# Attention scores computed twice, in both layouts, in a gated cross-attention and expert-layer kernel

### Which function is being tuned?

```python
# x, ctx: (16, 128, 128); 16 heads of 8; 8 experts of 64, 2 chosen; shared expert of 256
q = layernorm(x) @ Wq.T + bq ; k = ctx @ Wk.T + bk ; v = ctx @ Wv.T + bv      # split into heads
scores = einsum('bhqd,bhkd->bhqk', q, v) / sqrt(8)
scores = where(mask == 0, -1e9, scores)
attn = softmax(scores, axis=-1)
out = einsum('bhqk,bhkd->bhqd', attn, k)
x = x + tanh(g_xattn) * (merge_heads(out) @ Wo.T + bo)
h = layernorm(x)
cw = top-2 routing weights of sigmoid(h @ gate.T)       # better of 2 groups of 4, normalised, x 2.5
routed = einsum('tei,ehi,te->th', relu(h @ up.T)**2, down, cw)
shared = relu(h @ shared_up.T)**2 @ shared_down.T
return x + tanh(g_ffn) * (routed + shared)
```

### What was edited?

The scores are computed twice. The natural ones (queries on partitions) serve only the maxima. These are split into a high and a low bf16 part, transposed, and subtracted from transposed scores (keys on partitions) in PSUM, by 16 products of 128 columns for each batch. One exponential of 128x512 for each group then writes the transposed probabilities straight to where the sums over keys read them. The denominators come from a second set of products with a block of ones. Centring and the gate are folded into the output weights, so that one pair of products gives the centred, transposed x1 and another gives x1 with the router's logits. The layer norm of x is applied after the query projection. The expert features are ordered by place inside the expert, so that one transposed 128x128 tile of weights serves all four chunks. Identity and constants are made on the chip.

```diff
             def exponentials(j, g):
-
-                first = (j, g) == (0, 0)
-                if not first:
-                    act_e.wait_ge(s_max, GROUPS * j + g)
-                for i in range(IN_GROUP):
-                    h, row = g * IN_GROUP + i, i * GROUPS + g
-                    if first and i % HALF == 0:
-                        act_e.wait_ge(s_first_max, i // HALF + 1)
-                    act_e.activation(probs[:, j, g, i, :], first_ps(i // HALF, i % HALF, 1) if first else bank(j, g, i * P, P),
-                                     ACT.Exp, bias=neg_max[:, j, h:h + 1], accum_out=den[:, j, row:row + 1])\
-                        .then_inc(s_probs, 1)
-
-            def copy_probsT(j, g):
-                act_e.wait_ge(s_probsT_ps, GROUPS * j + g + 1)
-                act_e.activation(probsT[:, j, g, :, :].rearrange("p i q -> p (i q)"), bank(j, g), ACT.Copy)\
-                    .then_inc(s_probsT[j][g], 1)
-
-            def copy_inv_repT(j):
-                act_e.wait_ge(s_inv_repT_ps, j + 1)
-                act_e.activation(inv_repT[:, j, :], inv_repT_ps(j), ACT.Copy).then_inc(s_inv_repT, 1)
-
-            def copy_neg_cT(j):
-                act_e.wait_ge(s_neg_cT_ps, j + 1)
-                act_e.activation(neg_cT[:, j, :], neg_cT_ps(j), ACT.Copy).then_inc(s_neg_cT, 1)
+                act_e.wait_ge(s_second, GROUPS * j + g + 1)
+                act_e.activation(probsT[:, j, g, :, :].rearrange("p i q -> p (i q)"), bank(second(j, g)), ACT.Exp)\
+                    .then_inc(s_probs, 1)
+
...
+            def put_mask(j, g):
+                pe.matmul(first_ps(g), ident16[:, :], mask_add[:, j, :].unsqueeze(1).to_broadcast([P, IN_GROUP, P]),
                           start=True, stop=False)
 
...
+            def first_scores(j, g):
                 rows = slice(g * QUAD, (g + 1) * QUAD)
-                return pe.matmul(at, qT[rows, j, :], v_only[rows, j, heads, :], start=False, stop=True,
-                                 tile_position=(g * QUAD, 0))
-
...
-            def transpose_probs(j, g):
-                pe.wait_ge(s_probs, HEADS * j + (g + 1) * IN_GROUP)
+                pe.matmul(first_ps(g), qT[rows, j, :], v_only[rows, j, :, :], start=False, stop=True,
+                          tile_position=(g * QUAD, 0)).then_inc(s_first, 1)
+
+            def put_mask_T(j, g):
+                pe.matmul(bank(second(j, g)), mask_add[:, j, :], ident16[:, :].unsqueeze(1).to_broadcast([P, IN_GROUP, P]),
+                          start=True, stop=False)
+
+            def second_scores(j, g):
+                rows = slice(g * QUAD, (g + 1) * QUAD)
+                pe.matmul(bank(second(j, g)), vT[rows, j, :], q_only[rows, j, :, :], start=False, stop=False,
+                          tile_position=(g * QUAD, 0))
+
+            def subtract_max(j):
                 for i in range(IN_GROUP):
-                    last = pe.transpose(bank(j, g, i * P, P), probs[:, j, g, i, :], ident)
-                last.then_inc(s_probsT_ps, 1)
+                    for g in range(GROUPS):
+                        rows = slice(g * QUAD, (g + 1) * QUAD)
+                        part = pe.matmul(bank(second(j, g), i * P, P), head_rows[rows, i:i + 1].to_broadcast([QUAD, P]),
+                                         maxT[rows, j, :], start=False, stop=(i == IN_GROUP - 1), tile_position=(g * QUAD, 0))
+                        if i == IN_GROUP - 1:
+                            part.then_inc(s_second, 1)
+
+            def transpose_max(j):
+                pe.wait_ge(s_max16, j + 1)
+                pe.transpose(maxT_ps(j), max16[:, j, :], ident16[:, :]).then_inc(s_maxT_ps, 1)
 
             def sum_over_keys(j, g):
-
-                pe.wait_ge(s_probsT[j][g], 1)
-                at = GROUPS * j * BANK
+                pe.wait_ge(s_probs, GROUPS * j + g + 1)
+                at = sums_bank(j) * BANK
                 for i in range(IN_GROUP):
                     tile = (g * IN_GROUP + i) * QUAD
-                    last = pe.matmul(ps[i * QUAD:(i + 1) * QUAD, at:at + P], keys[:, j, tile:tile + QUAD],
-                                     probsT[:, j, g, i, :], start=(g == 0), stop=(g == GROUPS - 1), tile_position=(0, i * QUAD))
+                    pe.matmul(ps[i * QUAD:(i + 1) * QUAD, at:at + P], keys[:, j, tile:tile + QUAD],
+                              probsT[:, j, g, i, :], start=(g == 0), stop=False, tile_position=(0, i * QUAD),
+                              skip_group_check=True)
+                ones = ONES_AT - g * HEAD_DIM
+                for i in range(IN_GROUP):
+                    last = pe.matmul(ps[i * QUAD:(i + 1) * QUAD, at + P:at + 2 * P], ones_pad[:, ones:ones + QUAD],
+                                     probsT[:, j, g, i, :], start=False, stop=(g == GROUPS - 1), tile_position=(0, i * QUAD),
+                                     skip_group_check=True)
                 last.then_inc(s_sums, 1)
 
-            def transpose_inv(j):
-                pe.wait_ge(s_inv_rep, j + 1)
-                pe.transpose(inv_repT_ps(j), inv_rep[:, j, :], ident).then_inc(s_inv_repT_ps, 1)
+            def residual(j):
+                pe.wait_ge(s_xbT, 1)
+                pe.matmul(cT_ps(j), centre, xbT[:, j, :], start=True, stop=False)
+                pe.matmul(nat_ps(j), xbT[:, j, :], frame[:, P:], start=True, stop=False)
 
             def project_out(j):
-                pe.wait_ge(s_attnT, j + 1)
-                pe.matmul(wo_ps(j), attnT[:, j, :], ffn_c("wo"), start=True, stop=True).then_inc(s_wo, 1)
-
-            def transpose_neg_c(j):
-                pe.wait_ge(s_neg_c, j + 1)
-                pe.transpose(neg_cT_ps(j), neg_c[:, j, :], ident).then_inc(s_neg_cT_ps, 1)
-
-            def route(j):
-                pe.wait_ge(s_neg_cT, j + 1)
-                pe.matmul(logits_ps(j), neg_cT[:, j, :], ffn_c("gate"), start=True, stop=True).then_inc(s_logits, 1)
+                pe.wait_ge(s_attn, j + 1)
+                pe.matmul(cT_ps(j), wall[:, 0:P], attnT[:, j, :], start=False, stop=True).then_inc(s_cT_ps, 1)
+                pe.matmul(nat_ps(j), attnT[:, j, :], wall[:, P:], start=False, stop=True).then_inc(s_nat, 1)
 
...
+            def spread_weights(j):
+                pe.wait_ge(s_w, j + 1)
+                pe.transpose(weights_ps(j), w_rep[:, j, :, :].rearrange("p i e -> p (i e)"), ident).then_inc(s_weights, 1)
...
             pe.wait_ge(s_warm, 1)
             for _ in range(WARM_UP):
-                keep_busy(BANK)
+                pe.matmul(bank(0), warm[:, 0:P], warm[:, :], start=True, stop=True)
+            pe.wait_ge(s_ident, 1)
+            pe.wait_ge(s_x, 16)
+            for j in range(LOCAL):
+                last = pe.transpose(xT_ps[:, j * P:(j + 1) * P], x_sb[:, j, :], ident)
+            last.then_inc(s_xT_ps, 1)
             pe.wait_ge(s_ctx, 16)
-            project_values(0)
-            keep_busy(P)
+            pe.matmul(v_ps, ctx_c("wv"), ctx_c("ctx"), start=True, stop=True).then_inc(s_v_ps, 1)
             pe.wait_ge(s_q, 16)
-            transpose_xn(0)
-            project_values(1)
-            keep_busy(P)
-            project_queries(0)
-            pe.wait_ge(s_k, 16)
-            project_keys(0)
-            transpose_xn(1)
-            mask_first(0)
-            first_scores(0)
-            mask_first(1)
-            first_scores(1)
-            mask_group(0, 1)
-            scores(0, 1)
-            project_queries(1)
-            mask_group(0, 2)
-            scores(0, 2)
-            pe.wait_ge(s_probs, IN_GROUP)
-            project_keys(1)
-            transpose_probs(0, 0)
-            mask_group(0, 3)
-            scores(0, 3)
-            transpose_probs(0, 1)
-            mask_group(1, 0)
-            mask_group(1, 1)
-            scores(1, 0)
-            scores(1, 1)
-            transpose_probs(0, 2)
+            pe.wait_ge(s_centre, 1)
+            pe.matmul(wq_ps, centre, q_c("wq"), start=True, stop=True).then_inc(s_wq_ps, 1)
+            for j in range(LOCAL):
+                last = pe.matmul(k_ps[:, j * P:(j + 1) * P], ctx_c("ctx")[:, j * P:(j + 1) * P], ctx_c("wk"),
+                                 start=True, stop=True)
+            last.then_inc(s_k_ps, 1)
+            pe.wait_ge(s_xT, 1)
+            pe.wait_ge(s_wq, 1)
+            for j in range(LOCAL):
+                pe.matmul(qn_ps(j), xT[:, j, :], wq_c[:, :], start=True, stop=True).then_inc(s_qn_ps, 1)
+            pe.wait_ge(s_ident16, 1)
+            pe.wait_ge(s_mask[0], 1)
+            for g in range(GROUPS):
+                put_mask(0, g)
+            for j in range(LOCAL):
+                pe.wait_ge(s_qn, j + 1)
+                pe.transpose(qT_ps(j), qn[:, j, :], ident).then_inc(s_qT_ps, 1)
+            pe.wait_ge(s_v_only, 1)
+            pe.wait_ge(s_qT, 1)
+            for g in range(GROUPS):
+                first_scores(0, g)
+            pe.wait_ge(s_wo, 16)
+            pe.wait_ge(s_keys, 2)
```

(214 more changed lines are left out.)

519 lines of the change are left out of this document (187 added, 332 removed).

### What did one profiled run look like?

One profiled execution on the slowest core, in us unless ns is written; L12 is line 12 of the kernel. 1 busy time (PEld: TensorE's weight loads), 2 busy tenths in 40 slices (PEclk: granted clock), 3 DMA queues, 4 the chain that ended last, 5 costly groups with the idle time before them and its releaser, 6 DMA issues.

```text
span 51.8 us, 703 instructions; the slowest of 8 cores (50.4 to 51.9 us)
## 1 busy us (share of the span) xinstructions
PE 45.3 (87%) x214; PEld 24.7 (48%) x214; DVE 23.3 (45%) x84; ACT 22.2 (43%) x91; POOL 9.1 (18%) x24
## 2 busy tenths in 40 slices
PE   0998088999999999999999999999999896979900
PEld 0323065323340950730532650578975685959800
DVE  2004595320220290550780560552690399897720
ACT  0740034056076055190199092190243449997000
POOL 5401378900000000000000000000006016107500
PEclk9999996555555555555555555555559999999999
DMA  0199978500000000000000000000000000000011
GB/s 0 52 291 159 207 161 258 231 7 0 0 0 0 0 0 0 0 6 0 0 0 13 0 0 0 0 0 0 0 0 0 0 6 0 0 0 0 0 51 51
DMA packets 1587, 1.93 MB, mean 37 GB/s; under 512 B 304, under 2 KB 1328, under 8 KB 1584
## 3 DMA queue, kind: packets, MB, share of 16 engines
q1 hardware_dynamic: 1296, 1.51, 11.8%
q10 hardware_dynamic: 288, 0.39, 2.5%
HBM read 1.77 MB, written 0.13 MB: 37 GB/s over the span
## 4 chain that ended last, share of the span: by engine, by line
PE 68%; DMA 11%; DVE 7%; ACT 4%; SPq 3%; issue 2%; DVEq 0%
PE ps L428 28%; PE ps L459 15%; DMA ident_sb<-ident 11%; PE ps L421 8%; PE ps L468 7%; PE ps L515 4%; PE ps L478 2%; SPq L240 2%; ACT relu L341 1%; PE ps L416 1%; PE ps L408 1%; ACT w_rep L352 1%; PE ps L505 1%; PE ps L474 1%; PE ps L500 1%
## 5 line engine op out<-in xcount | busy, mean ns | idle before, releaser
L315 ACT ACTIVATE probs<-ps,neg_max 128x128 f32<-128x128 f32 x32 | 11.3, 369 | 12.3 <-DVE neg_max L636 9.8
L428 PE MATMUL ps<-v_only,qT 32*128 32x512 f32 (+1 forms) x18 | 14.9, 1042 | 0.0
L459 PEld LDWEIGHTS ps<-q_sb,probs 128*128 128x128 f32 x32 | 6.2, 222 | 6.4 <-ACT probs L315 3.4
L636 DVE TENSOR_REDUCE neg_max<-ps 128x4 f32<-128x512 f32 x7 | 4.7, 688 | 9.8 <-PE ps L428 9.8
L459 PE MATMUL ps<-q_sb,probs 128*128 128x128 f32 x32 | 8.6, 430 | 0.0
L315 ACT ACTIVATION_READ_ACCUMULATOR probs<-ps,neg_max 128x1 f32 x32 | 6.6, 207 | 0.0
L278 POOL TENSOR_TENSOR rstd<-var_eps,power 128x1 f32<-128x1 f32 x2 | 1.1, 558 | 31.2 <-DVE var_eps L604 31.2
L428 PEld LDWEIGHTS ps<-v_only,qT 32*128 32x128 f32 x18 | 4.0, 308 | 4.0 <-issue 4.0
L421 PE MATMUL ps<-mask_add,ident_sb 128*128 128x512 bf16 (+1 forms) x9 | 4.9, 572 | 0.2 <-DMA ident_sb<-ident 0.2
L642 DVE COPY probsT<-ps 128x512 f32<-128x512 f32 x6 | 4.1, 681 | 1.7 <-PE ps L459 1.7
L402 PE MATMUL ps<-warm 128*128 128x512 bf16 (+1 forms) x9 | 3.6, 539 | 1.2 <-DVE warm L773 1.2
(11 more groups left out here) (77 smaller groups left out, 50.1 us busy)
## 6 DMA issues: line engine op xcount, KB each, us to landing
ffn_sb<-ffn_w SPq DMA_DIRECT2D x1, 512.0 KB, 7.0
down_sb<-down_w SPq DMA_DIRECT2D x1, 384.0 KB, 7.5
ctx_sb<-ctx_w ACTq DMA_DIRECT2D x1, 192.0 KB, 3.6
k_sb<-k_w ACTq DMA_DIRECT2D x1, 192.0 KB, 4.3
q_sb<-q_w SPq DMA_DIRECT2D x1, 160.0 KB, 4.9
x_sb<-x SPq DMA_DIRECT2D x2, 64.0 KB, 3.7
mask_in<-masks SPq DMA_DIRECT2D x1, 128.0 KB, 4.6
out<-x SPq DMA_DIRECT2D x2, 64.0 KB, 1.6
```

Of the source, the lines that this page charges most:

```text
L315: act_e.activation(probs[:, j, g, i, :], first_ps(i // HALF, i % HALF, 1) if first else bank(j, g, i * P, P), ACT.Exp, bias=neg_max[:, j, ...
L428: return pe.matmul(at, qT[rows, j, :], v_only[rows, j, heads, :], start=False, stop=True, tile_position=(g * QUAD, 0))
L459: last = pe.transpose(bank(j, g, i * P, P), probs[:, j, g, i, :], ident)
L636: dve.tensor_reduce(neg_max[:, j, g * IN_GROUP:(g + 1) * IN_GROUP], bank(j, g).rearrange("p (i k) -> p i k", k=P), AX.X, ALU.max, negate=T ...
```

### What were the times without the change?

| what | us |
|---|---|
| time, median of 3 runs (lowest to highest) | 54.8 (54.36 to 55.14) |
| profiled execution, its slowest core (core 3): span from first to last instruction | 51.9 |
| spans of the 8 cores | 50.4 to 51.9 |
| TensorE busy / VectorE / ScalarE / GpSimd | 45.3 / 23.3 / 22.2 / 9.1 |
| last wait for input data on the chain of waits (q_w) ends | 6.84 |
| first mask product on the chain starts | 8.97 |
| last sum over keys on the chain ends | 40.18 |

### What did the forecast say?

The prediction took TensorE, its work and its clock, to bound the attention. Added work, removed transposes and 2 us back left near 55 us at clock 0.50; full clock for about 8 us saves 4: 51.0 us, range 45.5 to 56.5.

### Faster or slower?

Run time went down by 19.3%.

The changed kernel takes 43.84 us (median of 5 runs, 43.66 to 47.4) against 54.8 us before: a ratio of 0.807, 95% interval 0.797 to 0.816. The prediction had 51.0 us and a range down to 45.5. The profiled execution took 43.77 us; its slowest core spans 42.0 us, the eight 41.1 to 42.0. In the two longest runs (45.24 and 47.4 us) one core lagged behind the others, with a span of 43.5 and 45.6 us; the ratio leaves such runs out.

The account below looks back on a forecast made before the run.

Parts of the forecast that it names:

- TensorE's work and clock set the attention: Attention: TensorE fills 20 to 25 us wholly at clock 0.50; VectorE is busy 1.39 us, ScalarE 2.19 us.
- the doubled scores fit in seven slots: Attention: scores double but run in seven batches of 2.0 us, 14.0 us, about what the eight scores cost before.
- the added work, at one clock, is more than the transposes it removes: Attention: masks, ones products, small bf16 products and folded weights add 10.0 to 12.5 us; removed transposes save 8.4 us.
- at half clock throughout the time would stay near 55 us: Whole kernel: with the granted clock at 0.50 throughout, the time stays near 55 us.
- full clock for about 8 of 30 us, which saves 4: Attention: masks and fourfold scores fill all rows in the first 8 us, giving full clock there and saving 4 us.
- 1 us more to the first scores: Ahead of the attention: a longer way to the first scores costs about 1 us.
- 2 us back behind the attention: Behind the attention: one weight tile replaces four and the router skips waiting for separate centring, returning 2 us.
- The strongest way to the other side: Whole kernel: clock stays 0.50, small products run singly, long entry waits for copies; 57.5 us; chance of slower 0.22.

### Why the prediction missed by seven microseconds

The main cause of the measured 11 us is TensorE's clock. The changed kernel runs its whole attention at full clock (2.4 GHz; recorded mean 0.98 to 1.00 on every core), where the kernel before ran its attention at 1.2 GHz. How much that is can be read from the kernel before with only its idle gap filled: two cores held full clock and spanned 37.8 and 37.9 us, the six that lost it 48.5 to 49.4. What keeps the clock is the order of the products and the lack of an idle gap, not the new algorithm. The kernel before with its gap filled and its score products regrouped, so that three or four run abreast (at the same time, on different rows), kept full clock on every core and took 39.64 us, below the changed kernel's 43.84. The changed kernel with its scores one at a time lost the clock at 10.5 us on its slowest core and took 76.03. The regrouping alone, with the gap left in, took 44.51 us against 54.48, but there the clock was low until about 20 us: 8.0 us of that gain are four slots of 2.0 us fewer, which running abreast saves at half clock too.

Point by point:

- That TensorE's work and clock set the attention, and not VectorE or ScalarE: right. TensorE is busy 5.00 of 5 us there after the change as before.
- That the doubled scores fit in seven slots, as products on different rows run side by side: right, and four abreast took 1.07 to 1.14 us, as one alone does (1.05). The Trainium skill states the same in TensorEngine Tiling (Array Packing), section Key Properties: tiles work independently of each other. The trace agrees, up to four.
- That the added work, at one clock, is more than the transposes it removes: right in direction. The small bf16 products ran abreast (16 in 0.34 us for batch 1), and the ones products took 0.22 us a set at full clock, not the 0.59 at half clock that a set of sums took. At equal clock the old algorithm is the shorter one: two cores of the kernel before with its gap filled held 1.00 throughout and spanned 37.8 and 37.9 us, against 41.1 to 42.0. From first mask to last sums that is 17.7 us on one of them against 20.6, so 2.9 us at full clock, where the forecast had 1.6 to 4.1 at half clock.
- That at half clock throughout the time would stay near 55 us: too low. The forecast's own terms (1.6 to 4.1 more in the attention, 1 more ahead, 2 back behind) come to 0.6 to 3.1 us over 54.8, so 55.4 to 57.9. The changed kernel with its scores one at a time, less nine slots of 2.0 us, gives an estimate of 58.
- **The step that failed: full clock for about 8 of 30 us, which saves 4.** It held for the whole attention. First mask to last sums took 20.6 us instead of 31.2; against the 58 us estimated for half clock the full clock saved about 14, not 4. The slots are 1.06 instead of 2.00 us, a mask mostly 0.22 to 0.32 instead of 0.43 to 0.54. The 8 us were the stretch of the fourfold scores, and no row was given for why the clock should be low in the rest. Nor was it asked what had let it fall: on the slowest core of the kernel before it fell at about 7.7 us, just after an idle gap of 2.25 us and before the first score product at 9.11. Lone score products then went with a low clock until 38 us. Each of the two costs by itself, though not on every core. With the gap filled and the products still alone, the clock fell between 10.7 and 13.8 us on six of eight cores (42 of 48 over all executions). With a gap of 2.3 us put into the changed kernel, TensorE's products on one core had the lengths of half clock until about 12 us; that core lost the clock again at about 22.6 us, and it alone made 51.94 us of the time.
- 1 us more to the first scores: they start at 9.25 us after and 9.18 before, so no more. The smaller block with q_w (72 KB instead of 160) and transposes that need only x made up for the copies; the chain of waits has TensorE at work on data from 4.76 us, where it waited for the query weights until 6.84 before.
- 2 us back behind the attention: 1.9 us lost instead. VectorE works in program order, and its reciprocal for batch 1 stood behind the router scores of batch 0, which waited for GpSimd's power and ScalarE's exponential. It started at 29.83 us though its sums were there by 28.35, and a reciprocal of 128x128 takes 0.95 us where 128x16 was inverted before. With the two swapped the result was ready 1.4 us earlier. That is part of the 3.9 us between forecast and measurement; the rest these runs do not divide.
- The strongest way to the other side, the clock low throughout at 57.5 us, was a real one: the changed kernel with its scores one at a time took 76.03 us by the same mechanism.

Of the clock gate the Trainium skill says, in TensorE: Matmul & The Clock Gate, section What's actually happening, that the default state is throttled and that activity releases the throttle. Taken by the busy time of the records alone, this case doesn't follow it: TensorE is busy 5.00 of 5 us at 0.50 from 10 to 35 us in the kernel before. The number of rows at work isn't a full account either, as six of 48 cores held full clock with the same lone score products once the gap was filled. What exactly the clock follows is not settled by these runs.

### What carries over to other kernels?

Where products use a quarter of the rows, issue those on different rows back to back, masks first and scores after them: here the group cost what one does, and with no idle gap ahead the clock held. When a stretch is fully busy at 0.50, look for the clock before looking for work to remove, and try a reordering of the same products before a new algorithm; here that was worth 10 of 11 us, and closing an idle gap ahead of it 5 more. Since the slowest core sets the time, a kernel that keeps the clock narrowly pays for one core that loses it.

### What did the runs show of the hardware?

- A fully busy TensorE at half clock does not by itself get the clock back: 28 us at 0.50 in the kernel before. With its score products regrouped it was back near 20 us: on the slowest core within four score products abreast (1.55 us), on another already within the four masks ahead of them.
- The clock can fall under a TensorE that does not rest. In the changed kernel with its scores one at a time it fell at 10.5 us, in the second lone product, with no break of over 0.35 us since the warm-up products.
- The two levels differ among cores that run the same program on the same chip: 37.8 against 49.4 us of span for the kernel before with its gap filled.
- The granted clock of the records can miss it. Cores 0 and 2 of the kernel before are recorded at 1.000 with the same 2.00 us for a score product as core 3 at 0.50; the slowest core of the kernel with scores abreast is at 1.00 with 2.08 us for its first group. In the changed kernel with a gap put in, four masks took 1.91 us on one core and 1.03 on another, both recorded at 1.00. The length of a known product (512 columns of f32: 1.05 or 2.00 us) tells the clock more surely.
- The first seven warm-up products of 512 bf16 columns took 0.45 us each (3.17 in all) at a recorded 1.00, about the 0.43 of a mask at 0.50. With the gap filled, eleven more on a core that held the clock took 2.54 us, 0.23 each. So the changed kernel too starts at half clock: the lengths of its products become those of full clock at about 6 us.
